# Leads, scales and weight splitting rearranged in a tiled conditioning and feed-forward kernel

### Which function is being tuned?

```python
q_emb = relu(cond @ W3 + b3)
z = (32 * x + x.sum(tokens)) * q_emb          # x: 128 batches x 32 tokens x 256
h = relu(z @ W2c + b2)                        # 256 wide
hq = round(h * 127 / max(h)) / (127 / max(h))
x1, x3 = split(hq @ w13.T)                    # 704 each
g = relu(x1) ** 2 * x3
inner = g * rsqrt(mean(g * g) + eps) * norm_w
iq = quantised inner, by its own row maximum, as above
out = x + iq @ w2.T                           # 256 wide
```

### Which lines change?

It does the following.

- z is made five tiles ahead instead of four and has four slots instead of two. In the later steps it waits for the rounding (`gq_ready`) of tile s-1. In steps 0 to 2 it comes behind the powers.
- The power has three columns: the third is the row maximum of h to the power -1. One product then makes `127 / max(h)` beside the second step of the norm, and VectorE's reciprocal and multiplication per tile go (they stay for tiles 0 to 2).
- The floor of the row maximum is made by ScalarE, behind the squares, instead of by VectorE.
- The down weights come in two loads. ScalarE rounds the first half ahead of the steps and the second half in step 0; VectorE splits three blocks in step 0, and two blocks and the rest in step 1 (before: two blocks in step 1, three in step 2, the rest in step 3).
- The embedding's two products go to two PSUM banks with a count each, and two more warm-up matmuls are issued.

```diff
-SCALE_AHEAD = 4
+SCALE_AHEAD = 5
-WARM_UP = (6, 3, 2)
+WARM_UP = (6, 4, 3)
...
-        zT = sb("zT", [P, 2, KD, PER, N])
+        zT = sb("zT", [P, UNROLL, KD, PER, N])
...
+            return rec1[:, t.index:t.index + 1] if t.before(COND_AHEAD) else steps[:, (t.j + 1) % 2, 1:2]
...
             load_in(Tile(0, 3))
+            load_down(0)
             load_in(Tile(0, 4))
...
-            sp.dma_start(w2_raw[:], w2).then_inc(w2_loaded, 16)
+            load_down(1)
...
+                if not t.before(SCALE_AHEAD + DOWN_BEHIND):
+
+                    done(pool, gq_ready, t.ahead(-SCALE_AHEAD - 1))
                 x_loaded(pool, t)
-                done(pool, h_ready, t.ahead(-2))
+                done(pool, h_ready, t.ahead(-UNROLL))
...
-                if s.ahead(SCALE_AHEAD).live:
+                if s.ahead(SCALE_AHEAD).live and not s.before(DOWN_BEHIND):
                     scale_x(s.ahead(SCALE_AHEAD))
...
-                    pool.tensor_tensor(powers[:, t.j, :], squares[:, t.j, :], minus_half[:], ALU.pow).then_inc(powers_ready, 1)
+                    pool.tensor_tensor(powers[:, t.j, :], squares[:, t.q, 0:3], exponents[:], ALU.pow).then_inc(powers_ready, 1)
                     done(pool, powers_ready, t)
-                    pool.tensor_tensor(step2[:, t.j:t.j + 1], squares[:, t.j, 0:1], powers[:, t.j, 0:1], ALU.mult).then_inc(step2_ready, 1)
+                    pool.tensor_tensor(steps[:, t.j, :], squares[:, t.q, bass.ds(0, 2, 3)], powers[:, t.j, bass.ds(0, 2, 2)], ALU.mult).then_inc(steps_ready, 1)
...
+                if s.before(DOWN_BEHIND):
+                    scale_x(s.ahead(SCALE_AHEAD))
...
                     act.activation(gg[:, t.j, :], g[:, t.j, :], ACT.Square, scale=H ** -0.5, accum_out=ss[:, t.j:t.j + 1]).then_inc(ss_ready, 1)
+                    done(act, ss_ready, t)
+                    lowest = (QUANT_FLOOR / QMAX) ** 2
+                    act.activation(floor[:, t.j:t.j + 1], ss[:, t.j:t.j + 1], ACT.Copy, scale=lowest, bias=lowest * NORM_EPS).then_inc(floor_ready, 1)
...
+            round_down(0)
             run(act, step)
...
                 if s.first_is(0):
+                    split_down(0, CHUNKS // 2)
                     hidden(s.ahead(COND_AHEAD - 1))
-                if s.first_is(DOWN_BEHIND):
-                    split_down_rest()
...
                     bias_max(t)
-                    hidden_scale(t)
-                gate_floor(s)
-                done(dve, floor_ready, s)
+                peak_waits(s)
...
                 if s.first_is(1):
-                    split_down(0, 2)
-                if s.first_is(2):
-                    split_down(2, WHOLE)
+                    split_down(CHUNKS // 2, WHOLE)
+                    split_down_rest()
```

More of the change, by code:

```diff
@@ L105, in adaln_ffn_kernel @@
         normw_squared = sb("normw_squared", [P, H])
-        minus_half = sb("minus_half", [P, 2])
+        exponents = sb("exponents", [P, 3])
         eps_col = sb("eps_col", [P, 1])
@@ L137, in adaln_ffn_kernel @@
         per_inv1 = sb("per_inv1", [P, 2])
-        rec1 = sb("rec1", [P, 2])
-        inv1 = sb("inv1", [P, UNROLL])
+        rec1 = sb("rec1", [P, COND_AHEAD])
         ss = sb("ss", [P, 2])
         floor = sb("floor", [P, 2])
-        squares = sb("squares", [P, 2, 2])
-        powers = sb("powers", [P, 2, 2])
-        step2 = sb("step2", [P, 2])
+        squares = sb("squares", [P, UNROLL, 4])
+        powers = sb("powers", [P, 2, 3])
+        steps = sb("steps", [P, 2, 2])
         inv2 = sb("inv2", [P, UNROLL])
@@ L163, in adaln_ffn_kernel @@
         w13_loaded = [[sem(f"w13_loaded{part}_{bank}") for bank in range(2)] for part in range(PARTS)]
-        w2_loaded = sem("w2_loaded")
+        w2_loaded = [sem(f"w2_loaded{half}") for half in range(2)]
         zeros_ready = sem("zeros_ready")
@@ L204, in adaln_ffn_kernel @@
         powers_ready = sem("powers_ready")
-        step2_ready = sem("step2_ready")
+        steps_ready = sem("steps_ready")
         inv2_ready = sem("inv2_ready")
@@ L257, in product_bank, with inv1_of, scale_of, scale_known @@
             return ps_x1[:, 0, :] if t.first_is(TILES - 3) else ps_h[:, :] if t.first_is(TILES - 2) else ps_out[:, :]
+        def inv1_of(t):
+            return squares[:, (t.q - COND_AHEAD) % UNROLL, 2:3]
+        def scale_of(t):
+            return rec1[:, t.index:t.index + 1] if t.before(COND_AHEAD) else steps[:, (t.j + 1) % 2, 1:2]
+        def scale_known(engine, t):
+            if t.before(COND_AHEAD):
+                engine.wait_ge(rec1_ready, t.index + 1)
+            else:
+                done(engine, steps_ready, t.ahead(-COND_AHEAD))
         def slot(t):
@@ L282, in load_up, with load_down @@
                 sp.dma_start(w13_raw[:, part, bank, :, :], w13[:, part, bank, :, :]).then_inc(w13_loaded[part][bank], 16)
+            def load_down(half):
+                blocks = slice(half * CHUNKS // 2, (half + 1) * CHUNKS // 2)
+                sp.dma_start(w2_raw[:, blocks, :], w2[:, blocks, :]).then_inc(w2_loaded[half], 16)
             sp.dma_start(head_sb[:], head).then_inc(head_loaded, 16)
@@ L325, in _ @@
             pool.memset(ident[:], 0.0).then_inc(pool_const, 1)
-            for column, number in ((minus_half, -0.5), (eps_col, NORM_EPS)):
-                pool.memset(column[:], number).then_inc(pool_const, 1)
-            pool.wait_ge(pool_const, 3)
+            for columns, number in ((exponents[:, 0:2], -0.5), (exponents[:, 2:3], -1.0), (eps_col[:], NORM_EPS), (squares[:, :, 3:4], QMAX)):
+                pool.memset(columns, number).then_inc(pool_const, 1)
+            pool.wait_ge(pool_const, 5)
             pool.affine_select(out=ident[:], in_=ident[:], compare_op=ALU.not_equal, fill=1.0, base=0,
@@ L337, in scale_x @@
                     pool.wait_ge(qemb_n_ready, 1)
+                if not t.before(SCALE_AHEAD + DOWN_BEHIND):
+                    done(pool, gq_ready, t.ahead(-SCALE_AHEAD - 1))
                 x_loaded(pool, t)
-                done(pool, h_ready, t.ahead(-2))
-                pool.tensor_tensor(zT[:, t.j, :, :, :], xT[:, t.q, :, :, :], qemb_n[:, :, batches].unsqueeze(3).to_broadcast([P, KD, PER, N]),
+                done(pool, h_ready, t.ahead(-UNROLL))
+                pool.tensor_tensor(zT[:, t.q, :, :, :], xT[:, t.q, :, :, :], qemb_n[:, :, batches].unsqueeze(3).to_broadcast([P, KD, PER, N]),
                                    ALU.mult).then_inc(xq_ready, 1)
@@ L347, in scale_x @@
                     done(pool, zT_ready, t.ahead(-1))
-                pool.tensor_tensor(zT[:, t.j, :, :, :], zT[:, t.j, :, :, :], total_q[:, t.j, :, :].unsqueeze(3).to_broadcast([P, KD, PER, N]),
+                pool.tensor_tensor(zT[:, t.q, :, :, :], zT[:, t.q, :, :, :], total_q[:, t.j, :, :].unsqueeze(3).to_broadcast([P, KD, PER, N]),
                                    ALU.add).then_inc(zT_ready, 1)
@@ L355, in _ @@
             scale_x(Tile(0, 2))
+            scale_x(Tile(0, 3))
             pool.wait_ge(normw_loaded, 16)
             pool.tensor_tensor(normw_squared[:], normw_rows[:], normw_rows[:], ALU.mult).then_inc(normw_squared_ready, 1)
-            scale_x(Tile(0, 3))
+            scale_x(Tile(0, 4))
             def step(s):
-                if s.ahead(SCALE_AHEAD).live:
+                if s.ahead(SCALE_AHEAD).live and not s.before(DOWN_BEHIND):
                     scale_x(s.ahead(SCALE_AHEAD))
@@ L366, in step @@
                     done(pool, ss_ready, t)
-                    pool.tensor_tensor(squares[:, t.j, 1:2], ss[:, t.j:t.j + 1], eps_col[:], ALU.add).then_inc(var_ready, 1)
+                    pool.tensor_tensor(squares[:, t.q, 1:2], ss[:, t.j:t.j + 1], eps_col[:], ALU.add).then_inc(var_ready, 1)
                 t = s
@@ L372, in step @@
                     done(pool, peak_ready, t)
-                    pool.tensor_tensor(powers[:, t.j, :], squares[:, t.j, :], minus_half[:], ALU.pow).then_inc(powers_ready, 1)
+                    if t.first_is(0):
+                        done(pool, hb_ready, t.ahead(COND_AHEAD))
+                    pool.tensor_tensor(powers[:, t.j, :], squares[:, t.q, 0:3], exponents[:], ALU.pow).then_inc(powers_ready, 1)
                     done(pool, powers_ready, t)
-                    pool.tensor_tensor(step2[:, t.j:t.j + 1], squares[:, t.j, 0:1], powers[:, t.j, 0:1], ALU.mult).then_inc(step2_ready, 1)
-                    done(pool, step2_ready, t)
+                    pool.tensor_tensor(steps[:, t.j, :], squares[:, t.q, bass.ds(0, 2, 3)], powers[:, t.j, bass.ds(0, 2, 2)], ALU.mult).then_inc(steps_ready, 1)
+                    done(pool, steps_ready, t)
                     done(pool, y_ready, t.ahead(-UNROLL))
-                    pool.tensor_tensor(inv2[:, t.q:t.q + 1], step2[:, t.j:t.j + 1], powers[:, t.j, 1:2], ALU.mult).then_inc(inv2_ready, 1)
+                    pool.tensor_tensor(inv2[:, t.q:t.q + 1], steps[:, t.j, 0:1], powers[:, t.j, 1:2], ALU.mult).then_inc(inv2_ready, 1)
+                if s.before(DOWN_BEHIND):
```

(49 more changed lines are left out.)

### What did one profiled run look like?

One profiled execution on the slowest core, in us unless ns is written; L12 is line 12 of the kernel. 1 busy time (PEld: TensorE's weight loads), 2 busy tenths in 40 slices (PEclk: granted clock), 3 DMA queues, 4 the chain that ended last, 5 costly groups with the idle time before them and its releaser, 6 DMA issues.

```text
span 187.3 us, 4207 instructions
## 1 busy us (share of the span) xinstructions
PE 176.7 (94%) x1137; PEld 159.6 (85%) x1137; DVE 164.3 (88%) x429; ACT 131.9 (70%) x232; POOL 100.6 (54%) x231
## 2 busy tenths in 40 slices
PE   7999993999999999999999999999999999999873
PEld 3478983999999988999989988999989999999762
DVE  2688999769999899999999899999999999998881
ACT  2467976277887687786777687786777778887930
POOL 1585956545555456665555456665555555634230
PEclk9999999699999999999999999999999999999999
DMA  5991221113222122222222122222222111123202
GB/s 158 346 326 45 56 58 32 32 55 88 84 83 66 48 72 67 84 84 84 84 82 69 45 72 67 84 84 84 84 84 83 58 45 42 56 65 114 80 28 88
DMA packets 14845, 15.77 MB, mean 84 GB/s; under 512 B 1649, under 2 KB 13810, under 8 KB 14834
## 3 DMA queue, kind: packets, MB, share of 16 engines
q1 hardware_dynamic: 14834, 15.64, 27.2%
HBM read 11.44 MB, written 4.19 MB: 83 GB/s over the span
## 4 chain that ended last, share of the span: by engine, by line
PE 47%; DVE 26%; issue 11%; ACT 6%; POOL 4%; DMA 2%; DVEq 1%; SPq 1%; POOLq 0%
PE ps_x L427 22%; PE ps_out L454 13%; PE ps_h L409 9%; DVE g L567 6%; DVE gg L581 4%; DVE gq L625 4%; DVE gq L621 3%; DMA w_raw<-w 2%; DVE hb L593 2%; DVE w_lo L646 2%; DVE total L611 2%; ACT r L527 2%; ACT rr L530 2%; PE ps_turn_g L436 2%; DVE y L637 1%
## 5 line engine op out<-in xcount | busy, mean ns | idle before, releaser
L427 PE MATMUL ps_x<-w_hi,xqT 128*128 128x352 f32 x256 | 84.5, 332 | 0.0
L427 PE MATMUL ps_x<-w_lo,xqT 128*128 128x352 f32 x256 | 83.0, 326 | 0.0
L373 POOL TENSOR_TENSOR powers<-squares,minus_half 128x2 f32<-128x2 f32 x32 | 23.3, 729 | 56.6 <-DVE squares L581 56.5
L454 PE MATMUL ps_out<-w_hi,iqT 128*128 128x256 f32 x180 | 47.0, 297 | 3.1 <-issue 2.2
L427 PEld LDWEIGHTS ps_x<-w_hi,xqT 128*128 128x128 f32 x256 | 49.1, 192 | 0.8 <-ACT xqT L514 0.5
L427 PEld LDWEIGHTS ps_x<-w_lo,xqT 128*128 128x128 f32 x256 | 49.1, 192 | 0.1
L545 ACT ACTIVATE gg<-g 128x704 f32<-128x704 f32 x32 | 25.4, 793 | 17.6 <-DVE g L567 17.4
L454 PE MATMUL ps_out<-w_lo,iqT 128*128 128x256 f32 x150 | 37.4, 284 | 0.0
L454 PEld LDWEIGHTS ps_out<-w_hi,iqT 128*128 128x128 f32 x180 | 34.3, 191 | 3.6 <-issue 2.3
L409 PE MATMUL ps_h<-w2c_sb,zT 128*128 128x256 f32 x128 | 35.8, 403 | 1.2 <-POOL zT L348 0.8
L621 DVE SCALAR_TENSOR_TENSOR gq<-g,powers,normw_rows 128x512 int8<-128x512 f32 x64 | 33.7, 565 | 0.9 <-POOL powers L373 0.5
(11 more groups left out here) (57 smaller groups left out, 190.4 us busy)
## 6 DMA issues: line engine op xcount, KB each, us to landing
x_res<-x SPq DMA_DIRECT2D x32, 128.0 KB, 2.1
out<-y SPq DMA_DIRECT2D x32, 128.0 KB, 1.7
xT<-x_turned SPq DMA_DIRECT2D x31, 128.0 KB, 2.1
w_raw<-w SPq DMA_DIRECT2D x4, 352.0 KB, 5.4
w_raw<-w SPq DMA_DIRECT2D x1, 768.0 KB, 6.5
normw_rows<-norm_w SPq DMA_DIRECT2D x1, 352.0 KB, 5.7
head_sb<-head SPq DMA_DIRECT2D x1, 321.0 KB, 3.1
w2c_sb<-w_cond SPq DMA_DIRECT2D x1, 256.0 KB, 3.0
```

Source lines behind the costliest of these rows:

```text
L373: pool.tensor_tensor(powers[:, t.j, :], squares[:, t.j, :], minus_half[:], ALU.pow).then_inc(powers_ready, 1)
L427: last = pe.matmul(ps[:, bank, 0:HB], xqT[:, t.j, k, :], w[:, part, bank, k, :], start=(n == 0), stop=(n == len(parts) - 1))
L454: last = pe.matmul(ps[:, 0:D], iqT[:, t.j, k, :], w[:, k, :], start=(n == 0), stop=(n == len(parts) - 1))
```

### How long did it take before?

| what | value |
|---|---|
| median of 3 runs | 189.09 us (188.56 to 189.25) |
| the profiled execution's own time | 189.15 us |
| its span | 187.3 us |
| PE busy | 176.7 us (94%) |
| DVE busy | 164.3 us (88%) |
| ACT busy | 131.9 us (70%) |
| POOL busy | 100.6 us (54%) |
| chain of 84.7 to 106.3 us, by line | only DVE lines and issue |
| starts of `gg` L581 in four steps of the loop | 84.72, 90.08, 95.13, 100.34, 105.79 us |
| PEld `ps_h` L409 waiting for POOL `zT` L348 | 4.4 us in total, 13 times |
| `gq` L625 at 33.59 us, and at 178.05 us | 0.34 us, 0.35 us |
| POOL `step` L375, one column | 0.19 us at 86.59 |
| DVE before `g` L567 of the fifth tile, at 38.51 us | idle 2.07 us |
| POOL `powers` L373 waited for by DVE `gq` L621 at 180.32 us | 0.47 us |

### What happened to the run time?

The kernel now needs 3.6% less time.

The changed kernel took 182.2 us (median of 4 runs, 181.63 to 183.76) against 189.17 us before (median of 4): ratio 0.964, 95% interval 0.956 to 0.972. It is faster by 7.0 us; forecast were 6.1 us and 183.0 us. The profiled execution took 183.76 us, span 182.0 us. It is the longest of the four.

What follows compares the result with a forecast made beforehand. It took TensorE's stall and low clock at the start, and VectorE's 5.27 us step in the loop, as deciding. 189.1 - 3.5 (start) - 3.0 (loop) + 0.4 (tail) = 183.0 us, 180.8 to 187.0 in 8 of 10 cases.

Steps and rivals of the forecast that it cites:

- The stall named "issue": Start: TensorE's 2.17 us idle before its first down product ends where VectorE's last split piece ends; earlier split removes it.
- The start gives 3.5 us: Start: stall and low clock behind it go, 3.9 us at most; 3.5 taken, as down weights may arrive late.
- VectorE can follow only as its own work shrinks: Start: VectorE, idle 2.07 us during the stall, keeps up with an earlier TensorE only through its reduced work.
- VectorE limits the loop: Loop: the chain of waits is VectorE alone, 5.27 us a step; once relieved, TensorE takes over.
- a step of 4.7 with its waits: Loop: VectorE's step was to fall from 5.27 to about 4.7 us.
- 0.5 and 0.35 us a step: Loop: VectorE saves 0.5 us of small operations and waiting, and 0.35 on the last rounding piece with z behind it.
- TensorE's own step is 5.15 us, the loop gives 3 us: Loop: without waits for z TensorE needs about 5.15 us; 26 steps save some 0.12 each, 3 us.
- The waits for z (4.4 us): Loop: TensorE's weight-load waits for z, 4.4 us, partly overlapped by matmuls, were said to match the 3 us gain.
- The third column costs 0.26 us a step, and VectorE pays: Loop: the power's third column adds about 0.26 us, all paid by VectorE because the power ends as rounding begins.
- The tail costs 0.4 us: Tail: nothing hides the longer power or the floor behind ScalarE's squares, 0.4 us more.
- Rival: z on GpSimd makes the power late: Loop: z delays the power 0.8 us, VectorE's step 5.5 us, kernel 192.0 us; chance of slower 0.06.

### Why was the prediction right in outcome, and where its terms were off?

The main cause of the 7.0 us: the loop no longer runs at VectorE's step but at TensorE's, 5.01 us instead of 5.18 on average (4.1 us over 24 steps), and the last piece of the down split no longer holds TensorE for 2.17 us in step 3. The two loads, the rounding by halves and the earlier split of the down weights alone, in the kernel before, gave 2.2 us (187.0 against 189.2 us). There the 24 steps from step 4 to step 28 took 125.25 us, against 120.16 in the changed kernel: behind an undisturbed start the loop's part is worth 5.1 us. The tail took 0.7 us back. In the profiles the parts add up to 5.3 us; the changed kernel's was 1.6 us above its median, and no profile shows where the shorter executions save the rest.

That the total came within 0.8 us of the forecast is in part luck. In the profiles the start gave 1.9 us where 3.5 were forecast, the loop 4.1 where 3.0 were, and the tail cost 0.7 where 0.4 was: the errors offset each other.

- *The stall named "issue" is a wait for VectorE's last split piece.* Right. With only the down weights' part in the kernel before, the idle time and the low clock behind it were gone.
- *The start gives 3.5 us.* The mechanism was right, the size depends on the execution. Step 4 (by the start of its condition product) came 1.9 us earlier in the changed kernel's profile and 2.5 to 4.7 us in the six variants of the experiments. The two lowest figures, 1.9 and 2.5 us, are those of the two profiles with a clock of 0.79 between 8 and 16 us. In the others the gain goes with the moment at which TensorE's matmuls reach their full rate: 4.7 and 4.1 us earlier where that was by about 6 us, 3.6 and 3.3 where it was at about 9, and 3.2 in the kernel with the down weights' part alone, at about 12.5 us as in the kernel before. So 3.2 us are the split's; that the clock at the very start makes the rest is argued from this order alone. Whether the embedding's two banks and the added warm-up matmuls bring that moment forward is open, since they were not run by themselves. In the kernel with the down weights' part alone, 1 us of the 3.2 was given back in the loop. The prediction had said that VectorE can follow only as its own work shrinks; this is the size where it does not shrink: the engine that limits the loop had used the stall to catch up.
- *VectorE limits the loop, and relief of it turns the loop over to TensorE.* Right. Shown from both sides: with the small work (reciprocal, multiplication and floor) back on VectorE and z no longer kept off the rounding, but all else as changed, the loop was at 5.24 us a step and the kernel at 187.5 us. With only one of the two undone it stayed at 5.01 us (181.4 and 183.6 us). VectorE's busy time fell from 4.92 us in a step of 5.27 to 4.27 us in one of 5.01 (69.98 and 63.91 us of 75), where a step of 4.7 with its waits was forecast. The prediction took both as needed parts of a sum, 0.5 and 0.35 us a step; each was enough, since VectorE's step was only 0.26 us above TensorE's.
- *TensorE's own step is 5.15 us, the loop gives 3 us.* This is the term that was mis-sized. It was read from steps that still had small waits in them: the four matmuls of the condition product took 1.12 us at 99.59 us of the kernel before, and 1.02 us at 37.81. The chain after shows 5.01 us, and the trace before had it too, in the five steps from 37.81 to 62.84 us. The loop gave 4.1 us.
- *The waits for z (4.4 us) match the gain.* A match, but not its cause. With z ready a step early and VectorE's load as before (small work back, no wait for the rounding), TensorE's weight loads still stood idle 4.0 us ahead of the same product, and the step was 5.24 us. The product waits for z and for VectorE to have emptied the same bank, and the two came together. In the kernel before, timeline of the loop:

```profile
88.42 0.62 POOL L348 TENSOR_TENSOR zT<-zT,total_q 128x256 f32<-128x256 f32 x1
...
88.80 0.08 DVE L593 DVE_READ_ACCUMULATOR2_ANT inv<- 128x1 f32 x1
...
89.09 0.30 PEld L409 LDWEIGHTS ps_h<-w2c_sb,zT 128*128 128x128 f32 x2 [0.34 <-POOL zT L348]
```

  VectorE is done at 88.88 us, z at 89.04, the load begins at 89.09. In that kernel with z a step early, z for this product was ready by 98.00 us at the latest, and the load begins 0.12 us behind VectorE:

```profile
97.39 0.61 POOL L363 TENSOR_TENSOR zT<-zT,total_q 128x256 f32<-128x256 f32 x1
...
102.38 0.08 DVE L613 DVE_READ_ACCUMULATOR2_ANT squares<- 128x1 f32 x1
...
102.58 0.73 PEld L426 LDWEIGHTS ps_h<-w2c_sb,zT 128*128 128x128 f32 x4 [0.30 <-issue]
```

- *The third column costs 0.26 us a step, and VectorE pays.* It costs 0.16 (0.86 against 0.70 us), and in the loop nobody pays, since TensorE sets the step.
- *The tail costs 0.4 us.* From step 28 on it took 0.68 us more. With the small work back on VectorE and the power of two columns it took 25.2 us in all three kernels that had this, where the changed kernel took 25.9. The two kernels with the longer power in which z did not wait for the rounding took 26.7 and 26.8 us in their profiles, each with a granted clock of 0.50 for over 3 us in this part; why it fell there is not shown. Of the 0.68 us, 0.21 lie on the last tile's path from the squares to the last residual (177.24 to 184.60 before, 171.72 to 179.29 after), 0.16 of it by the power. The other 0.47 us lie between step 28 and those squares (15.62 against 15.16 us) and were not traced to one instruction.
- *Rival: z on GpSimd makes the power late.* The power did come late, but it cost nothing. In the kernel after, z's second half holds GpSimd beside the row maximum:

```profile
95.30 0.94 DVE L610 CUSTOM_DVE_ANT_0 gg<-gg,normw_squared,floor 128x704 f32<-128x704 f32 x1
95.41 1.30 POOL L369 TENSOR_TENSOR zT<-zT,total_q 128x256 f32<-128x256 f32 x1
96.16 0.08 DVE L610 DVE_READ_ACCUMULATOR2_ANT squares<- 128x1 f32 x1
```

  The row maximum is ready at 96.24 us and the power begins at 96.93, 0.69 us behind; in the kernel before it was 0.15 us (85.66 and 85.81). That is 0.5 us of the 0.8 that the rival named. But the power is ready at 97.79, and VectorE's gate is done only at 98.01, since it had waited for ScalarE.

The last rounding piece reads g and the norm's weights, both from SBUF. Beside a z product on GpSimd it took 0.71 us, without one 0.345. The Trainium skill, "SBUF — State Buffer", section "Who interferes with whom", says that a VectorE instruction with two SBUF inputs contends with a GpSimd instruction that reads SBUF, and that the port pair they share is an exclusive lock. The traces agree: in the kernel before a z product ran from 87.33 to 88.06 us, and the piece that had started at 87.50 ended at 88.20, 0.14 us behind the product. The rounding of 512 and of 128 columns, from 62 to 137 us of the kernel before, tells what 0.14 us is:

```profile
L621 DVE SCALAR_TENSOR_TENSOR gq<-g,powers,normw_rows 128x512 int8<-128x512 f32 x14 | 10.8, 775 | 0.2
...
L621 DVE SCALAR_TENSOR_TENSOR gq<-g,powers,normw_rows 128x128 int8<-128x128 f32 x14 | 4.8, 341 | 0.0
```

384 columns more took 434 ns more, so by this estimate 128 columns take 0.145 us: the piece seems to have worked on all its columns only when the z product was over. The wait also falls on GpSimd: the second half of z grew from 0.64 to 0.92 us on average, as it now meets the row maximum.

### What carries over to other kernels?

Two engines within 5% of each other share a loop: work out each one's own step first, from steps in which it does not wait, since the gain stops at the second one, and several ways of relieving the first are then worth no more than one of them. Here one waiting line that keeps GpSimd's z off VectorE's rounding brought the loop from 5.24 to 5.01 us a step by itself. A wait with a named releaser can have a second one, here 0.16 us earlier: removing the named one then gives no more than that difference. In a profile's first microseconds, compare the spacing of equal matmuls before you trust a printed clock of 1.00. Of an idle stretch called "issue", look for an instruction of another engine that ends right where it ends.

### What did the runs show of the hardware?

- The power on GpSimd took 0.70 us with two columns and 0.86 with three, where a product of one or two columns took 0.19 to 0.20. If the cost grows evenly, these two sizes give an estimate of 0.16 us a column and 0.38 us besides.
- A one-column addition on GpSimd (0.19 us alone) took 0.84 us when VectorE's row maximum, with two SBUF inputs, was under way, and that row maximum then took 1.23 instead of 0.94 us (the kernel without z's wait).
- A granted clock of 0.50 stood for over 3 us between 10 and 15 us in two of the seven profiles taken after the kernel before's (the changed kernel and six variants), for about 2 us or more in the last 9 us in three others, and in none of them at 33 us. Four executions of the changed kernel, at mean clocks of 1.00 and 0.991, took 181.6 to 181.7 and 182.7 to 183.8 us.
- TensorE's matmuls reached their full rate by about 6 us in four of the eight profiles, at about 9 us in two and at about 12.5 us in two. The start of the kernel is the same where the small work is back on VectorE with z's wait and without it, yet the moment was by about 6 us in one and at 9 in the other. The Trainium skill, "TensorE: Matmul & The Clock Gate", section "Part 1: The HAM clock gate", says that the point where the clock rises varies from run to run of one kernel. This agrees with it as far as one profile of each kernel can show.
